# Two edge aggregations that sum in PSUM banks by node tile, and gathers with fixed index addresses

### Which function is being tuned?

```python
# layer 1: weighted sum of the neighbours' rows, no heads
h = x @ W
msgs = h[src] * norm[:, None]
out = jax.ops.segment_sum(msgs, dst, num_segments=N)
...
# layer 2: scores, softmax over the edges of a node, then
scores = jnp.einsum('ehd,ehd->eh', q[dst], k[src] + ep[:, None, :]) * scale
...
out = jax.ops.segment_sum(attn[:, :, None] * v[src], dst, num_segments=n)
...
# layer 3
alpha = a_src[src] + a_dst[dst] + a_edge
...
msg = xp[src] * attn[:, :, None]
out = jax.ops.segment_sum(msg, dst, num_segments=n)
```

### Which lines change?

Each aggregation owns one PSUM tensor of four banks. Step s adds its product into the bank j(s) mod 4 without starting a new sum, and then TensorE clears the bank (j(s)+1) mod 4 by a product of zeros in bf16, with one row of contraction. ScalarE copies bank (j(s)-1) mod 4 to the place of node tile j(s)-1 in `acc`, in every step, and the last tile once at the end. VectorE's running sum is gone. The bank and place offsets are made once by integer operations in the first stage, kept in HBM, and loaded in each aggregation; PE and ACT now each read eight offsets into registers every four steps (PE read none, ACT four). In all four walks the gathers stand 832 times in the program, each with its indices read at a fixed address of the table, and the index copies and their semaphores are gone.

```diff
+                j = k.step_j[0:1, :]
+                v(nc.vector.tensor_scalar(bank_i[:, 0, :], j, 1.0, None, ALU.add))
+                v(nc.vector.tensor_scalar(bank_i[:, 1, :], j, 3.0, None, ALU.add))
...
+                v(nc.vector.tensor_scalar(places[:, 3, :], bank_i[:, 0, :], float(AW), None, ALU.mult))
+                dve.sem_inc(s_places, 1)
...
@@ aggregate, GpSimd (the scores and layer 3 likewise)
-                def body(it, u):
-                    t = it * UNROLL + u
-                    if u % half == 0:
-                        h = u // half
-                        nc.gpsimd.tensor_copy(idx[:, h, :], k.src[:, ds(t, half)]).then_inc(s_idx, 1)
-                        pool.wait_ge(s_idx, it * 2 + h + 1)
-                    wait(pool, s_used, t - R + 1)
-                    pool.sem_inc(s_turn, 1)
-                    pool.indirect_dma_start(got[:, u % R, :], None, table,
-                                            bass.IndirectOffsetOnAxis(idx[:, u // half, u % half:u % half + 1], 0)
-                                            ).then_inc(s_got[u % R], 16)
-                ticks(pool, NS, UNROLL, 0, body)
+                nc.gpsimd.memset(zeros[:, :], 0.0).then_inc(s_zero, 1)
+                for t in range(NS):
+                    if t >= R:
+                        pool.wait_ge(s_used, t - R + 1)
+                    pool.indirect_dma_start(got[:, t % R, :], None, table,
+                                            bass.IndirectOffsetOnAxis(k.src[:, t:t + 1], 0)
+                                            ).then_inc(s_got[t % R], 16)
@@ aggregate, VectorE
-                        dve.wait_ge(s_mm, s + 1)
-                        wait(dve, s_cur, s)
-                        wait(dve, s_acc, s - W + 1)
-                        nc.vector.scalar_tensor_tensor(
-                            out=cur[:, r % W, 0:width], in0=cur[:, (r - 1) % W, 0:width], scalar=k.same[:, ds(s, 1)],
-                            in1=pa[r % W][:, 0:width], op0=ALU.mult, op1=ALU.add).then_inc(s_cur, 1)
@@ aggregate, TensorE
+                clear = lambda at: nc.tensor.matmul(banks[:, at], zeros[0:1, 0:P], zeros[0:1, 0:width], start=True,
+                                                    stop=True, skip_group_check=True)
...
+                    if u % 4 == 0:
+                        for n in range(2):
+                            at[n] = offsets(nc, places[0:1, n, ds(t, 4)], mybir.EngineType.PE, (BANKS - 1) * 512)
                     pe.wait_ge(s_rhs, t + 1)
-                    wait(pe, s_cur, t - W + 1)
+                    wait(pe, s_acc, t - 1)
+                    own, following = at[0][u % 4], at[1][u % 4]
...
+                    nc.tensor.matmul(banks[:, ds(own, width)], sel[:, u % W, :], rhs, start=False, stop=True,
+                                     skip_group_check=True).then_inc(s_mm, 1)
+                    clear(ds(following, width)).then_inc(s_clear, 1)
@@ aggregate, ScalarE
-                    act.wait_ge(s_cur, s + 1)
+                    wait(act, s_mm, s)
                     wait(act, s_acc, s)
-                    nc.scalar.activation(k.acc[:, ds(act_j[0][u % 4] * AW, width)], cur[:, u % W, 0:width],
+                    nc.scalar.activation(k.acc[:, ds(at[1][u % 4], width)], banks[:, ds(at[0][u % 4], width)],
                                          ACT.Copy).then_inc(s_acc, 1)
```

More of the change, by code:

```diff
@@ L33 @@
 AW = H * C1
+BANKS = 4
 CH = P // H
@@ L110, in walk_tables @@
         same_i = sb("same_i", [P, NS], I32)
+        bank_i = sb("bank_i", [1, 2, NS], I32)
+        places = sb("places", [1, 4, NS], I32)
         pad_key = sb("pad_key", [1, P])
@@ L157, in walk_tables @@
         s_act = sem("actc")
+        s_places, s_kept = sem("places"), sem("kept")
         full = (ET - 1) * P
@@ L210, in _ @@
                 sp.wait_ge(s_lod, 32)
+                sp.wait_ge(s_places, 1)
+                sp.dma_start(k.places.ap(), places[:, :, :]).then_inc(s_kept, 16)
                 sp.dma_start(lo_next[:, :], k.lod.ap()[1:NPAD + 1].rearrange("(t p) -> t p", p=P)).then_inc(s_lon, 16)
+                sp.wait_ge(s_kept, 16)
                 sp.wait_ge(s_key0, 16)
@@ L353, in _ @@
                 v(nc.vector.memset(k.same[:, 0:1], 0.0))
+                j = k.step_j[0:1, :]
+                v(nc.vector.tensor_scalar(bank_i[:, 0, :], j, 1.0, None, ALU.add))
+                v(nc.vector.tensor_scalar(bank_i[:, 1, :], j, 3.0, None, ALU.add))
+                bank = lambda out, a: nc.vector.tensor_scalar(out, a, BANKS - 1, 9, ALU.bitwise_and,
+                                                              ALU.logical_shift_left)
+                v(bank(places[:, 0, :], j))
+                v(bank(places[:, 1, :], bank_i[:, 0, :]))
+                v(bank(places[:, 2, :], bank_i[:, 1, :]))
+                v(nc.vector.tensor_scalar(bank_i[:, 0, :], j, -1.0, 0.0, ALU.add, ALU.max))
+                v(nc.vector.tensor_scalar(places[:, 3, :], bank_i[:, 0, :], float(AW), None, ALU.mult))
+                dve.sem_inc(s_places, 1)
                 for c0 in range(0, NT + NC, NC):
@@ L415, in globals_of @@
     k.ij = nc.dram_tensor("steps_ij", [2, SB * P], I32)
+    k.places = nc.dram_tensor("steps_places", [1, 4, NS], I32)
     k.lod = nc.dram_tensor("first_edge", [NPAD + P], F32)
@@ L603, in _, with offsets @@
                         sp.wait_ge(stored[n], 16 * nst * len(range(n, NT, OB)))
+def offsets(nc, table, engine, top):
+    _, v = nc.values_load_multi_w_load_instructions(
+        table, engines=(engine,), min_val=0, max_val=top,
+        skip_runtime_bounds_check_because="made from j(s), which is clamped to the last node tile")
+    return v
 def aggregate(nc, tag, k, table, weights):
-    R, W, LAG = 8, 4, 2
+    R, W = 8, 4
     width = AW if weights else D
@@ L614, in aggregate @@
         sem = lambda name: c.enter_context(nc.semaphore(f"{tag}_{name}"))
-        idx = sb("ag_idx", [P, 2, UNROLL // 2], I32)
+        zeros = sb("ag_zeros", [1, AW], BF16)
         got = sb("ag_got", [P, R, width])
@@ L618, in aggregate @@
         wgt = sb("ag_wgt", [P, W, AW]) if weights else None
[L619 to L623, removed]
+        places = sb("ag_places", [1, 4, NS], I32)
+        banks = c.enter_context(nc.psum_tensor(f"{tag}_ag_sum", [P, BANKS * 512], F32))
@@ L624, in aggregate, with _ @@
+        s_zero, s_got = sem("ag_szero"), k.got
+        s_rhs, s_mm, s_acc, s_clear = sem("ag_rhs"), sem("ag_mm"), sem("ag_acc"), sem("ag_clear")
         s_used = s_rhs if weights else s_mm
+        s_places = sem("ag_splaces")
         with nc.Block() as block:
+            @block.sync
+            def _(sp):
+                sp.dma_start(places[:, :, :], k.places.ap()).then_inc(s_places, 16)
+                sp.wait_ge(s_places, 16)
             @block.gpsimd
             def _(pool):
-                half = UNROLL // 2
+                nc.gpsimd.memset(zeros[:, :], 0.0).then_inc(s_zero, 1)
[5 more added lines that the diff above has]
+                                            ).then_inc(s_got[t % R], 16)
+            @block.vector
+            def _(dve):
@@ L641, in _ @@
-                ticks(pool, NS, UNROLL, 0, body)
[L643 to L648, removed]
+                    wait(dve, s_mm, t - W + 1)
+                    last = nc.vector.tensor_scalar(sel[:, u % W, :], k.iota[:, :], k.drel[:, ds(t, 1)], None,
+                                                   ALU.is_equal)
@@ new lines, in body @@
+                    if weights:
+                        dve.wait_ge(s_got[u % R], 16 * fills(it, u, UNROLL, R) + k.seen[u % R])
+                        last = nc.vector.tensor_tensor(
+                            wgt[:, u % W, :].rearrange("p (h c) -> p h c", h=H),
+                            got[:, u % R, :].rearrange("p (h c) -> p h c", h=H),
+                            k.edge[:, ds(t * H, H)].unsqueeze(2).to_broadcast([P, H, C1]), ALU.mult)
+                    last.then_inc(s_rhs, 1)
+                ticks(dve, NS, UNROLL, 0, body)
@@ new lines, in _ @@
+            @block.tensor
+            def _(pe):
+                clear = lambda at: nc.tensor.matmul(banks[:, at], zeros[0:1, 0:P], zeros[0:1, 0:width], start=True,
+                                                    stop=True, skip_group_check=True)
+                pe.wait_ge(s_zero, 1)
+                for n in range(BANKS):
+                    last = clear(slice(n * 512, n * 512 + width))
+                last.then_inc(s_clear, 1)
+                pe.wait_ge(s_places, 16)
+                at = [None, None]
@@ L650, in body @@
                 def body(it, u):
                     t = it * UNROLL + u
[L652 to L663, removed]
@@ L664, in body @@
-                    r = u - LAG
-                    if live(it, r, UNROLL, NS):
-                        s = it * UNROLL + r
-                        dve.wait_ge(s_mm, s + 1)
-                        wait(dve, s_cur, s)
-                        wait(dve, s_acc, s - W + 1)
```

(64 more changed lines are left out.)

### What did one profiled run look like?

The page is one execution under the profiler, slowest core; times in us unless marked ns, Lnnn a source line. Parts: engine busy times, 40 slices in busy tenths (PEclk is TensorE's granted clock), DMA queues, the critical chain, the costliest instruction groups (busy, mean ns, idle before and its releaser), DMA issues. The chain is left out here.

```text
span 6496.2 us, 123745 instructions
## 1 busy us (share of the span) xinstructions
PE 4840.8 (75%) x18536; PEld 2930.3 (45%) x18537; DVE 4229.9 (65%) x12334; ACT 2525.8 (39%) x8178; POOL 3654.6 (56%) x4116
## 2 busy tenths in 40 slices
PE   0308888888487888888058888886998788888880
PEld 0204333333175666666023333333898555555550
DVE  6344555555557788787577777775422678777889
ACT  3204333333227777777023333333334233333333
POOL 2063777777306777777057777774200666666665
PEclk9956555555599999999555555556999778777875
DMA  4312333333124444444223333331001333333331
GB/s 129 89 44 90 95 96 97 95 96 96 51 79 116 119 120 121 119 120 121 49 69 98 98 99 97 98 99 51 1 0 40 99 91 96 95 91 91 97 86 42
DMA packets 381978, 565.43 MB, mean 87 GB/s; under 512 B 197291, under 2 KB 269193, under 8 KB 381540
## 3 DMA queue, kind: packets, MB, share of 16 engines
q0 software_dynamic: 168144, 464.55, 25.8%
q1 hardware_dynamic: 213652, 99.22, 5.8%
HBM read 516.95 MB, written 48.11 MB: 87 GB/s over the span
## 5 line engine op out<-in xcount | busy, mean ns | idle before, releaser
L703 ACT ACTIVATE acc<-p_ag_cur 128x256 f32 (+1 forms) x1664 | 698.0, 419 | 1596.9 <-DVE p_ag_cur L671 1596.9
L671 DVE SCALAR_TENSOR_TENSOR p_ag_cur<-p_ag_cur,same,p_ag_p 128x256 f32<-128x256 f32 (+1 forms) x1664 | 800.3, 481 | 558.6 <-PE p_ag_p L687 536.0
L683 PE MATMUL p_ag_p<-p_ag_wgt,p_ag_sel 128*128 128x264 f32 x1664 | 966.9, 687 | 185.3 <-DVE p_ag_wgt L659 166.2
L687 PE MATMUL p_ag_p<-p_ag_got,p_ag_sel 128*128 128x256 f32 x1664 | 985.9, 702 | 157.6 <-DMA p_ag_got<-t,p_ag_idx 124.8
L1096 POOL DMA_INDIRECT le_got<-t_xp,le_idx x832 | 848.1, 1019 | 401.3 <-issue 191.6
L638 POOL DMA_INDIRECT p_ag_got<-t_v,p_ag_idx x832 | 803.9, 966 | 319.7 <-issue 219.5
L638 POOL DMA_INDIRECT p_ag_got<-t,p_ag_idx x832 | 796.1, 957 | 319.0 <-issue 223.9
L852 POOL DMA_INDIRECT sc_got<-t_k,sc_idx x832 | 795.6, 956 | 319.1 <-issue 193.6
L1269 PE MATMUL le_pa<-le_wgt,le_sel 128*128 128x264 f32 x1664 | 741.7, 540 | 59.1 <-DVE le_wgt L1230 47.7
L687 PEld LDWEIGHTS p_ag_p<-p_ag_got,p_ag_sel 128*128 128x128 f32 x1664 | 412.7, 308 | 730.5 <-DMA p_ag_got<-t,p_ag_idx 538.4
L683 PEld LDWEIGHTS p_ag_p<-p_ag_wgt,p_ag_sel 128*128 128x128 f32 x1664 | 393.7, 294 | 758.0 <-DVE p_ag_wgt L659 591.1
(11 more groups left out here) (311 smaller groups left out, 8077.8 us busy)
## 6 DMA issues: line engine op xcount, KB each, us to landing
sc_ef<-in_edge_attr_dram SPq DMA_DIRECT2D x832, 32.0 KB
p_ag_got<-t,p_ag_idx POOLq DMA_INDIRECT x832, 2.7
sc_got<-t_k,sc_idx POOLq DMA_INDIRECT x832, 2.8
p_ag_got<-t_v,p_ag_idx POOLq DMA_INDIRECT x832, 2.8
le_got<-t_xp,le_idx POOLq DMA_INDIRECT x832
t_v<-p_pj_b SPq DMA_DIRECT2D x49, 132.0 KB, 1.7
t_xp<-p_pj_b SPq DMA_DIRECT2D x49, 132.0 KB, 1.8
t<-p_pj_b SPq DMA_DIRECT2D x49, 130.0 KB, 2.7
```

The costliest lines, as they stand in the source:

```text
L671: nc.vector.scalar_tensor_tensor(out=cur[:, r % W, 0:width], in0=cur[:, (r - 1) % W, 0:width], scalar=k.same[:, ds(s, 1)], in1=pa[r % W][: ...
L683: nc.tensor.matmul(pa[u % W][:, 0:AW], sel[:, u % W, :], wgt[:, u % W, :], start=True, stop=True).then_inc(s_mm, 1)
L687: nc.tensor.matmul(pa[u % W][:, 0:D], sel[:, u % W, :], got[:, u % R, :], start=True, stop=True).then_inc(s_mm, 1)
L703: nc.scalar.activation(k.acc[:, ds(act_j[0][u % 4] * AW, width)], cur[:, u % W, 0:width], ACT.Copy).then_inc(s_acc, 1)
```

### What were the times without the change?

| what | of the kernel before |
|---|---|
| median of 3 runs | 6517.26 us |
| span of the profiled execution | 6496.2 us |
| PE, DVE, ACT, POOL busy | 4840.8, 4229.9, 2525.8, 3654.6 us |
| gathers of the scores (L852), 832 | 795.6 us busy, 319.1 us idle before them |
| index copies of the scores (L848), 104 | 20.9 us busy |
| gathers of layer 3 (L1096), 832 | 848.1 us busy, 401.3 us idle before them |
| `cur` updates of both aggregations (L671), 1664 | 800.3 us busy |
| 700 to 1600 us: idle of DVE before L671, until PE | 422.5 us |
| 1700 to 2300 us: idle of PE's weight load before L925, with register reads ahead of it | 103.3 us in 211 times |

### What was predicted before the run?

GpSimd's gathers were taken to set the pace of both aggregations, TensorE perhaps next: 6517 - 90 - 99 - 90 - 20 + 10 = 6228 us, forecast as 6245 us with some stall left, range 6170 to 6500 us.

### What happened to the run time?

New time over old: 1.0085, so slower.

The changed kernel takes 6569.61 us (median of 4 runs, 6566.41 to 6571.80) against 6514.97 us (4 runs): the ratio is 1.0085, with a 95% interval of 1.007 to 1.0099. It is slower by 0.85%, where 6245 us was forecast.

What follows compares the result with a forecast made beforehand.

Steps and rivals of the forecast that it cites:

- The gathers' gain: Gathers at fixed addresses, 1.256 us a step: 90 us less in layer 1, 99 in layer 2, about 90 in the scores.
- The other estimate: In each walk, fixed index addresses save only the index copies: 104 x 0.78 = 81 us.
- The lost running sum off the path: In the aggregations, dropping VectorE's running sum gains nothing, as VectorE was busy half of the time.
- I expect the added work to raise the clock in most of the stretch: In the aggregations, added TensorE work raises its clock, as in the scores at 0.9 or more; TensorE stays under 1.256 us.
- The way to slower: In both aggregations the clock stays near 1.2 GHz: 1.59 us a step, kernel near 6790 us; chance of slower 0.18.
- Layer 3: Layer 3's walk also waits on VectorE, so its written-out gathers were put at only 20 us of gain.
- The small costs: In the first stage, some ten small VectorE operations and a store add about 10 us.

### Why was the prediction wrong?

**The main cause.** The changed kernel clears a bank in each step by a product of zeros with one row of contraction, and that makes TensorE the pacemaker of both aggregations: 200 of 200 us busy at a granted clock of 0.50 (1.2 GHz), and 1.465 and 1.492 us a step against 1.365 and 1.375 us before. These 83 and 97 us outweigh what the rest of the change gains. With the clears left out, the aggregations ran at 1.252 us a step and the kernel took 6166.6 us. With 128 rows of zeros in place of one, and not a column less, they ran at 1.252 us too and the kernel took 6162.0 us. So the height of one row is the cause. It acts in two ways, and both are measured. At one and the same clock of 0.50, a step with the one-row clear takes 1.47 us and one with the 128-row clear 1.07 us where TensorE has a queue of work: with one row the weight loads of the clear and of the product don't run ahead under the work before them, and this exposes 0.40 us a step. And the clock itself stayed at 0.50 with one row, where 128 rows brought it to 0.91 to 0.96. By these rows the first way is enough, since 1.07 to 1.22 us fits into the gathers' 1.252 us at 1.2 GHz. That is an estimate: no run held the clock low under 128-row clears for a whole aggregation, and what each way gives of the 408 us is not measured apart.

**The gathers' gain (three walks at 90 to 99 us each).** Its size was right. With the written-out gathers alone the aggregations fell by 94 and 89 us and the scores by 91 us, and the kernel took 6232.3 us, ratio 0.9584. (The other estimate, 81 us of index copies a walk, was somewhat low; the sum rightly went by the pace of 1.256 us, measured at 1.252.) In the changed kernel only the scores kept it (-93 us): in the aggregations GpSimd no longer sets the pace. With the old gathers put back under the bank sums the two aggregations took the same 1217.5 and 1240.2 us.

**The lost running sum off the path.** Right in layer 1: the aggregation took 1040.1 us with written-out gathers and the running sum, and 1040.5 us without the sum and the clears. Not quite in layer 2, where VectorE was busy 152 of 200 us before the change, and not half: there it took 1053.7 and 1040.4 us. The gathers themselves lasted 963 ns on average with the running sum and 947 ns without, and the idle time between them was the same. In the changed kernel the full TensorE hides these 13 us.

**"I expect the added work to raise the clock in most of the stretch ... then TensorE stays under 1.256 us."** This is the step that failed. TensorE took 1.465 and 1.492 us a step, and neither of its two supports held. The first was the clock, by analogy with the scores, which run at 0.9 or more. But by its records TensorE is no busier there: over the scores of the kernel before it was busy 164 of 200 us at 0.99, in the aggregation 173 of 200 us at 0.53. A busy record says only that TensorE was occupied. Under one-row clears it was occupied all the time, and the clock stood at 0.50 for 1200 us on end, lower than the 0.53 of before. A second one-row clear in each step left it at 0.50 and cost 0.21 us more. The Trainium skill, on its page "TensorE: Matmul & The Clock Gate", section "What's actually happening", says that the default state is throttled and that activity releases the throttle. The trace agrees that work can raise it, as with the 128-row clears, but here a TensorE without a gap in its records stayed at the lower level. The second support was that a queue of work would hide the exposed weight load. With one-row clears the queue was full and the loads stayed exposed: 1.15 us from the start of a product to that of its clear, where the same product took 0.85 us at the same clock with 128-row clears. By that estimate this support alone, had it held, would have kept the step under 1.256 us without a faster clock.

**The way to slower.** It was named rightly, clock near 1.2 GHz and a full TensorE, but priced too high: 1.59 us a step and 6790 us, against 1.465 and 1.492 us and 6569.6 us. The product was put at 1.22 us, the length of its record, and took 1.15 us from its start to that of the clear; the register reads, put at 0.12 us a step, cost nothing that shows. The clear, put at 0.25 us, takes 0.32 us to the next product, and a second one 0.21 us. The chance given to this way was too small, for the row that spoke for it, 173 of 200 us busy at 0.53, was sounder than the analogy against it.

**Layer 3 (20 us forecast, 37 us measured).** The size was near, the reason wrong. With the gathers alone changed layer 3 took 1271.6 us, as before (1270.4 us); with the bank sums and the old gathers it took 1230.7 us. What ended are stops of VectorE, 3.1 us in each pass of layer 3's loop, shown in the last section.

**The small costs.** 10 us were forecast for the offsets. All stretches outside the walks together grew by 24 us. Only 3.9 us of them stand ahead of the first aggregation; 17 us are work that TensorE still had to do after the last gather of each aggregation (10.8 and 16.4 us, against 5.0 and 5.0 us before), and so belong to the slow step too.

### What carries over to other kernels?

Before work is added to an engine that is busy 87% of a stage, price it at the clock that the stage is granted, and count the faster clock, or a load hidden under other work, only when a run has shown it. Let a clear or filler product on TensorE span all 128 rows, as the products beside it do, and measure it against the one-row form: here the clear's own record grew from 0.39 to 0.42 us at 1.2 GHz, the step shrank from 1.47 to 1.07 us at the same clock, and the kernel lost 408 us of 6570. With that one edit the whole change pays: 6162.0 us against 6502.8 us, and 70 us less than the gathers alone, 52 us of them in layer 3 and 15 us in layer 2's aggregation. And where a change has two parts, the good one can hide what the other does: the gathers alone gave 4.2%, the bank sums alone took the kernel from 6513.7 to 6658.5 us (one run each).

### What did the runs show of the hardware?

**The rows of a product bear on what overlaps and on the clock, little on its own time.** At a granted clock of 0.50, fp32 products of 128 rows and 256 columns followed by bf16 clears of 256 columns came every 1.47 us with clears of one row and every 1.07 us with clears of 128 rows. The second of two one-row clears in a row added only 0.21 us, which points to the change between one row and 128 as what costs. Why a load doesn't run ahead there is not shown. The same page of the Trainium skill, section "LDWEIGHTS (loading the stationary operand)", says that a weight load is priced by its columns, not by the rows of contraction. The trace agrees only roughly: at 1.2 GHz the records of the two loads of 128 columns are 0.10 us with one row and 0.15 us with 128.

With one-row clears the granted clock was 0.50, without clears 0.57 to 0.66, with 128-row clears 0.90 to 0.96, for the same main products. The one-row clear thus left the clock lower than no clear at all, though the products also came more slowly under it (136 in 200 us against 160).

**Where a loop's code can cost time.** In the kernel before, VectorE stood still once in each of the 24 passes of layer 3's loop, waiting for nothing the profile shows. The instructions of that line in the kernel before, and what ended the idle time:

```profile
L1230 DVE TENSOR_TENSOR le_wgt<-le_got,le_ex x832: 405/418/500, 5081.3 to 6347.4; 128x264 f32<-128x264 f32 x167
its engine sat idle before it (us, times) until:
  issue: 73.8, 24
```

The same line in the changed kernel:

```profile
L1246 DVE TENSOR_TENSOR le_wgt<-le_got,le_ex x832: 405/421/472, 5189.2 to 6420.7; 128x264 f32<-128x264 f32 x167
its engine sat idle before it (us, times) until:
  ACT le_ex L1354: 5.6, 10
```

The stops, 3.1 us each and 74 us together, are gone, and layer 3 is 37 us shorter; about half came back as longer waits of VectorE for TensorE (156 us before, 204 us after). The queue that fetches instructions moved 161 packets before, 184 with the gathers alone changed (which kept the stops, 72.5 us) and 46 with the banks alone (which lost them); the changed kernel moved 68, and so did all its variants with the clear left out, doubled or made higher, none of which has the stops. VectorE's code of layer 3 is the same in all of them, and what differs ahead of it is the aggregations' code. That the stop is a fetch at the loop's end, and depends on where the loop lies in the stream, is argued from this; no run moved the loop by itself.
